# The retrieval block of a three-stage kernel, with VectorE's row additions, rankings and pick settling in another order

## The chip, the core and the metric

The kernel runs on one core of one Trainium2 chip. A core has five engines with a queue each: TensorE (PE in the profile, PEld for its weight loads), VectorE (DVE), ScalarE (ACT), GpSimd (POOL) and SyncE (SP, which issues most DMAs). The engines wait for one another through semaphores only. The metric is the device time of one execution in microseconds (us); the kernel before takes 2332.49 us (median of three runs, 2332.08 to 2333.42).

## The reference, cut to what matters

The input is `x` (8 x 512 x 256) and a context (8 x 64 x 256), in float32. Three stages each add to `x`: attention to the context, a retrieval of experts with product keys, and attention by the context to `x`; a linear layer follows. The change is inside the second stage, which is

```
q = (xn @ w_q.T)                      # batch-normalised rows
sim = einsum(q, keys)                 # 2 halves x 8 heads x 64 keys for each row
s, i = top_k(sim, 8)                  # of each half
all_scores = sx[..., :, None] + sy[..., None, :]      # 8 x 8 pairs
scores, pk = top_k(all_scores, 8)     # 8 experts of 4096 for each head
w_down, w_up = key_in[idx], key_out[idx]
o = gelu(einsum(x, w_down)) * softmax(scores)
x = x + einsum(o, w_up)
```

The kernel gathers nothing. It multiplies every row with all 4096 experts, takes the gelu of it all, multiplies that by a dense matrix of weights that is zero outside the picked experts, and multiplies the product with all 4096 rows of `key_out`.

## The kernel before, in words

`attend_context`, `retrieve_experts` and `attend_latents` run one after the other with a barrier between them. `retrieve_experts` treats the 4096 rows in 16 blocks of 256 rows; a block has two halves (t = 0 and 1) of 128 rows, one row to a partition. Each engine runs a written-out program: some work ahead of the loop, a loop over blocks whose body is that engine's function `turn`, and a last `turn` apart. The order inside a `turn` is fixed by hand; only semaphores tie the engines together.

For one block and half the work is this, with the names that the profile shows:

- *scores* (TensorE, L694, `b_x_norm`): similarity of the half's rows with all keys, into two PSUM banks. One pair of banks serves both halves, so the scores of a half wait until the half before has been read (`topk_read`).
- *rank_keys* (VectorE, L846 and L852): the eight best keys of each head and half, and where they are. *rank_pairs* (L857 to L871): the 64 sums, the best eight of them, `b_delta` (the differences to the best) and `b_coords` (their places). Its last instruction raises `topk_done`.
- *exps* (ScalarE, L800): the exponentials of `b_delta`. *place_picks* (GpSimd, L623 to L633): `b_hit`, from which the experts' numbers follow; it raises `map_done`.
- *settle* (VectorE, L876 to L890): the experts' numbers and softmax shares into `b_cat`, once `map_done` and `exp_done` are there; it raises `cat_ready`.
- *turn_picks* (TensorE, L713): three transposes of `b_cat` into a PSUM bank; *take_picks* (VectorE, L902 to L909) reads them.
- *one_hots* (VectorE, L920 and L933): one-hot rows in float16 in two parts, h = 0 and h = 1; each part lets TensorE start on half of *weights* (TensorE, L731, 128 matmuls for a block's half in 8 groups over 4 PSUM banks).
- *gate* (VectorE, L944): multiplies the gelus (`key_rows`) by each of the 8 groups and so gives their banks back.
- *down* (TensorE, L56 to L58): rows times `key_in` in 16 groups for the whole block, with the gelu of each group on ScalarE (L805); two PSUM banks, so a group waits for the gelu of the second group before it. *up* (TensorE, L740): 32 slices for each half, then *add_rows* (VectorE, L950), which adds to the rows that SyncE has loaded and later stores.

TensorE's `turn` before (L745 to L759) is down groups 0 to 7, turn_picks(0), down groups 8 to 15, weights(0), the next block's scores(0), turn_picks(1), 24 slices of up(0), weights(1), the other 8 slices of up(0), half of up(1), the next block's scores(1), the other half of up(1). VectorE's `turn` (L953 to L968) is settle(0), rank_pairs(1), take_picks(0), one_hots(0), gate(0), settle(1), take_picks(1), one_hots(1), gate(1), add_rows(0), then for the next block rank_keys(0), rank_pairs(0) and rank_keys(1), and add_rows(1). `b_coords`, `b_delta` and `b_expo` exist once and serve both halves.

## Time and profile before

| what | value |
|---|---|
| median of three runs | 2332.49 us |
| the profiled execution's own time | 2334.46 us |
| its span, first to last instruction | 2332.7 us |
| mean granted TensorE clock | 0.971 of full speed |
| TensorE busy | 2080.3 us, 89% of the span |
| VectorE busy | 1752.0 us, 75% |
| ScalarE busy | 749.6 us, 32% |
| GpSimd busy | 429.0 us, 18% |

In the page's picture of the span in 40 slices of 58 us, slices 5 to 24 or so are the retrieval stage, and its clock line gives the granted clock in tenths of full speed (9 is 0.9 or more):

```profile
PE   5658999999999999999999996899899899889987
DVE  5755887798788888888889885586685858676684
PEclk9877999999999999999999998999999999999999
```

The busy shares are means over stages with different limits. The retrieval stage is read below from the timeline of one of its blocks.

### The profile page before, as it was taken

The numbers are of one execution on the slowest core, as the hardware profiler recorded it, in microseconds if no ns is written. First come the engines' busy times: TensorE is split into PE (matmuls) and PEld (weight loads), VectorE is DVE, ScalarE is ACT, GpSimd is POOL, SyncE is SP. The second block draws the span as 40 slices with busy tenths as digits, with TensorE's granted clock in tenths as the row PEclk, the third lists the DMA queues.
The fourth block names the chain that finished last, engine by engine and source line by source line (L and its number), as shares of the span: only waits on it lengthen the run. The fifth ranks groups of instructions, "written<-read, shape, count | busy, mean of one in ns | idle before, by whom it ended". The sixth has DMA issues, their size and how long they took to land. (4 is left out here: it accounts for less than half of the span.)

```text
span 2332.7 us, 42050 instructions
## 1 busy us (share of the span) xinstructions
PE 2080.3 (89%) x14854; PEld 1731.0 (74%) x14854; DVE 1752.0 (75%) x5180; ACT 749.6 (32%) x1431; POOL 429.0 (18%) x438
## 2 busy tenths in 40 slices
PE   5658999999999999999999996899899899889987
PEld 4447788888888889888888885666676666767675
DVE  5755887798788888888889885586685858676684
ACT  4434022112211222012211220454554545454452
POOL 4323133212331133113311331100000000000000
PEclk9877999999999999999999998999999999999999
DMA  5450000000000000000000001000000000000000
GB/s 162 165 180 12 8 7 13 13 7 7 13 13 9 8 10 13 13 7 7 13 13 7 7 10 64 18 2 27 0 27 0 27 16 11 27 0 27 0 19 10
DMA packets 51147, 57.97 MB, mean 25 GB/s; under 512 B 4001, under 2 KB 46241, under 8 KB 51105
## 3 DMA queue, kind: packets, MB, share of 16 engines
q1 hardware_dynamic: 48928, 53.23, 7.1%
q10 hardware_dynamic: 2176, 4.19, 0.5%
q8 instruction: 24, 0.39, 0.1%
q14 instruction: 19, 0.15, 0.0%
HBM read 40.64 MB, written 16.78 MB: 25 GB/s over the span
## 5 line engine op out<-in xcount | busy, mean ns | idle before, releaser
L740 PE MATMUL b_bank<-key_up,key_rows 128*128 128x256 f32 x2048 | 452.4, 380 | 0.0
L740 PEld LDWEIGHTS b_bank<-key_up,key_rows 128*128 128x128 f32 x2048 | 388.1, 191 | 58.0 <-issue 7.2
L731 PE MATMUL b_bank<-b_weigh_v,b_hot_u 128*128 128x64 f16 x4096 | 250.5, 252 | 53.3 <-DVE key_rows L944 51.0
L56 PE MATMUL b_bank<-b_x_hi,b_key_lo 128*128 128x256 f32 x1024 | 290.7, 284 | 0.0
L731 PEld LDWEIGHTS b_bank<-b_weigh_v,b_hot_u 128*128 128x128 f16 x4096 | 241.9, 127 | 61.0 <-DVE b_weigh_v L933 58.0
L57 PE MATMUL b_bank<-b_x_lo,b_key_hi 128*128 128x256 f32 x1024 | 285.9, 279 | 0.0
L58 PE MATMUL b_bank<-b_x_hi,b_key_hi 128*128 128x256 f32 x1024 | 285.5, 279 | 0.0
L805 ACT ACTIVATE key_rows<-b_bank 128x512 f32<-128x512 f32 x256 | 153.3, 599 | 289.6 <-PE b_bank L58 289.6
L1450 ACT ACTIVATE c_probs<-c_score,c_nmax 128x576 f32<-128x576 f32 x256 | 189.0, 740 | 175.4 <-DVE c_nmax L1562 171.1
L800 ACT ACTIVATE b_expo<-b_delta 128x64 f32<-128x64 f32 x32 | 8.2, 257 | 670.9 <-DVE b_coords L871 670.8
L1562 DVE TENSOR_REDUCE c_nmax<-c_score 128x1 f32<-128x576 f32 x256 | 188.0, 753 | 24.5 <-PE c_score L58 24.0
L1273 PE MATMUL c_turn<-ident,c_probs 128*128 128x128 f32 (+1 forms) x1184 | 171.7, 276 | 32.8 <-ACT c_probs_t L1432 21.9
L933 DVE TENSOR_TENSOR b_weigh_v<-b_hot_v,b_part 64x1024 f16<-64x1024 f16 x256 | 198.5, 814 | 0.9
L56 PE MATMUL c_score<-c_k_hi,c_q_lo 128*128 128x288 f32 x512 | 167.7, 328 | 29.4 <-ACT c_probs L1450 27.9
L57 PEld LDWEIGHTS b_bank<-b_x_lo,b_key_hi 128*128 128x128 f32 x1024 | 192.6, 188 | 0.6 <-issue 0.2
L56 PEld LDWEIGHTS b_bank<-b_x_hi,b_key_lo 128*128 128x128 f32 x1024 | 192.5, 188 | 0.6 <-issue 0.2
L58 PEld LDWEIGHTS b_bank<-b_x_hi,b_key_hi 128*128 128x128 f32 x1024 | 192.5, 188 | 0.0
L1273 PEld LDWEIGHTS c_turn<-ident,c_probs 128*128 128x128 f32 (+1 forms) x1184 | 128.0, 135 | 75.2 <-issue 53.1
L944 DVE TENSOR_TENSOR key_rows<-key_rows,b_bank 128x512 f32<-128x512 f32 x256 | 162.4, 684 | 18.0 <-PE b_bank L731 16.1
L57 PE MATMUL c_score<-c_k_lo,c_q_hi 128*128 128x288 f32 x512 | 151.1, 295 | 0.0
L58 PE MATMUL c_score<-c_k_hi,c_q_hi 128*128 128x288 f32 x512 | 150.4, 294 | 0.0
L623 POOL CAST b_coords_f<-b_coords 128x128 f32<-128x128 uint32 x32 | 9.3, 291 | 757.7 <-DVE b_coords L871 757.7
(220 smaller groups left out, 3759.6 us busy)
## 6 DMA issues: line engine op xcount, KB each, us to landing
a_xa<-in_x_dram SPq DMA_DIRECT2D x8, 512.0 KB, 3.5
a_xr<-in_x_dram SPq DMA_DIRECT2D x8, 512.0 KB, 4.8
key_rows<-in_L_ffn_key_in_dram SPq DMA_DIRECT2D x8, 512.0 KB, 4.8
key_up<-in_L_ffn_key_out_dram SPq DMA_DIRECT2D x8, 512.0 KB, 5.8
x_rows<-a_x SPq DMA_DIRECT2D x8, 512.0 KB, 3.5
x_norm_t<-a_xt ACTq DMA_DIRECT2D x8, 512.0 KB, 2.8
b_x_raw<-x_norm_t SPq DMA_DIRECT2D x16, 256.0 KB, 2.7
b_x_rows<-x_rows SPq DMA_DIRECT2D x16, 256.0 KB, 2.6
```

The costliest lines, as they stand in the source:

```text
L56: pe.matmul(out, w_lo, x_hi, start=start, stop=False)
L57: pe.matmul(out, w_hi, x_lo, start=False, stop=False)
L58: return pe.matmul(out, w_hi, x_hi, start=False, stop=stop)
L623: pool.tensor_copy(coords_f[:, :, :], coords[:, :, :]).then_inc(picks_read.sem, 1)
L731: last = pe.matmul(o, hot_u[h][:, m, :], weigh_v[h][:, m, k, :, :], start=(k == 0), stop=(k == 1))
L740: last = pe.matmul(up_b[t][:, 0:D], gated[:, v, t * P:(t + 1) * P], key_up[:, v, :], start=(v == 0), stop=(v == NV - 1))
L805: act.activation(gated[:, 2 * g:2 * g + 2, :].rearrange("p v n -> p (v n)"), down_b[g % 2][:, :], ACT.Gelu) \
L933: last = dve.tensor_tensor(weigh_v[h][on, :, k, r, :].rearrange("p m (a b) -> p m a b", b=4), hot_v[on, :, :].rearrange("p m (a b) -> p m ...
L944: dve.tensor_tensor(g, g, w_b[q % BANKS][:, :].rearrange("p (v n) -> p v n", n=16), ALU.mult).then_inc(h_done.sem, 1)
L1273: last = pe.transpose(turn_bank(n)[0:w, t * P:(t + 1) * P], probs[hh % 2][:, t, fc * P:fc * P + w], ident[:, :])
L1450: act.activation(probs[hh % 2][:, t, :].rearrange("p (a n) -> p a n", a=2), score_v[k % 2], ACT.Exp, bias=nmax[:, k:k + 1], accum_out=sums ...
L1562: dve.tensor_reduce(out=nmax[:, k:k + 1], in_=score_v[k % 2], op=ALU.max, axis=AXXY, negate=True).then_inc(max_done.sem, 1)
```

## The change

VectorE's `turn` is now take_picks(0), one_hots(0), settle(1), gate(0), take_picks(1), one_hots(1), gate(1), then for the next block rank_keys(0) and rank_pairs(0), then add_rows(0), then rank_keys(1), rank_pairs(1) and settle(0) of the next block, then add_rows(1). So both halves' rankings, and the settling of the first half, are done one block ahead, and the row additions come behind rankings. The rankings of the first block, both halves, and its first settling stand ahead of the loop.

TensorE's turn_picks(0) moves from behind down group 7 to behind down group 2, turn_picks(1) moves ahead of the scores, and the second scores stand behind 8 slices of up(1) where 16 were. ScalarE takes both exponentials of the next block at the end of its `turn`, and GpSimd both place_picks. `b_coords`, `b_delta` and `b_expo` are doubled, `upper` gets a buffer of its own (`b_upper`) where it was laid over `b_coords`, and `cat_ready` is now also waited for by place_picks and exps, since `b_hit` and `b_expo` are reused across halves. The operations, their sizes and their number are the same. In the diff the hunk with the start values of semaphores is left out.

```diff
--- before.py
+++ after.py
@@ -538,16 +538,16 @@
         pairs = sb("b_pairs", [P, H, TOP, TOP])
         top = sb("b_top", [P, H, TOP])
         top_at = sb("b_top_at", [P, H, TOP], U32)
-        coords = sb("b_coords", [P, 2, PICKS], U32)
+        coords = [sb(f"b_coords{t}", [P, 2, PICKS], U32) for t in range(2)]
         coords_f = sb("b_coords_f", [P, 2, PICKS])
         at_f = sb("b_at_f", [P, 2, H, TOP])
         hit = sb("b_hit", [P, 2, H, TOP, TOP])
-        delta = sb("b_delta", [P, H, TOP])
-        expo = sb("b_expo", [P, H, TOP])
+        delta = [sb(f"b_delta{t}", [P, H, TOP]) for t in range(2)]
+        expo = [sb(f"b_expo{t}", [P, H, TOP]) for t in range(2)]
         total = sb("b_total", [P, H])
         share = sb("b_share", [P, H])
         expert = sb("b_expert", [P, 2, PICKS])
-        upper = coords[:, 0, :].bitcast(F32)
+        upper = sb("b_upper", [P, PICKS])
         cat = sb("b_cat", [P, 3, 2, PICKS])
         uv = sb("b_uv", [P, 2, PICKS, 4], F16)
         part = sb("b_part", [P, 2, PICKS, 4], F16)
@@ -559,13 +559,13 @@
         sims_done, topk_read = sig("b_sims", 2, 2), sig("b_topk_read", 2, 1)
         topk_done, map_done, exp_done = sig("b_topk", 2), sig("b_map", 2), sig("b_exp", 2)
         picks_read = sig("b_picks_read", 4, 2)
-        cat_ready, tr_done = sig("b_cat", 2), sig("b_tr", 2)
+        cat_ready, tr_done = sig("b_cat", 2, 2), sig("b_tr", 2)
         gen_ready, w_done = sig("b_gen", 4, 1), sig("b_w", 2 * GROUPS, GROUPS)
         h_done = sig("b_h", 2 * GROUPS, BANKS)
         down_done, gelu_done = sig("b_down", 16), sig("b_gelu", 16, 2)
         up_done, x2_done = sig("b_up", 2), sig("b_x2", 2, 2)
         rows_in, kept = sig("b_rows_in", 16), sig("b_kept", 32, 32)
-        DVE_FIRST, DVE_TURN = 5, 24
+        DVE_FIRST, DVE_TURN = 12, 24
         POOL_TILE = 5
         dve_own, pool_own = sig("b_dve_own"), sig("b_pool_own")
         block = own.enter_context(nc.Block())
@@ -620,7 +620,8 @@
             def place_picks(j, t, chain):
 
                 wait_apart(pool, topk_done.sem, topk_done.at(j, t + 1), passed.sem)
-                pool.tensor_copy(coords_f[:, :, :], coords[:, :, :]).then_inc(picks_read.sem, 1)
+                wait_apart(pool, cat_ready.sem, cat_ready.at(j, t), passed.sem)
+                pool.tensor_copy(coords_f[:, :, :], coords[t][:, :, :]).then_inc(picks_read.sem, 1)
                 pool.tensor_copy(at_f[:, :, :, :], best_at[:, :, :, :]).then_inc(picks_read.sem, 1)
                 pool.wait_ge(picks_read.sem, picks_read.at(j, 2 * t + 2))
                 for a in range(2):
@@ -642,16 +643,17 @@
                     .then_inc(xl_ready.sem, 1)
 
             def turn(j, more):
-                chain = Chain(pool, pool_own.sem, j * (2 * POOL_TILE) + POOL_TILE)
-                place_picks(j, 1, chain)
+                chain = Chain(pool, pool_own.sem, (j + 1) * (2 * POOL_TILE))
                 if more:
                     split_low(j + 1)
-                if more:
                     place_picks(j + 1, 0, chain)
-                assert chain.n == (2 * POOL_TILE if more else POOL_TILE), chain.n
+                    place_picks(j + 1, 1, chain)
+                assert chain.n == (2 * POOL_TILE if more else 0), chain.n
 
             split_low(0)
-            place_picks(0, 0, Chain(pool, pool_own.sem))
+            first = Chain(pool, pool_own.sem)
+            place_picks(0, 0, first)
+            place_picks(0, 1, first)
             with pool.Fori(0, BLOCKS - 1) as i:
                 turn(i, True)
             turn(BLOCKS - 1, False)
@@ -743,20 +745,20 @@
                     last.then_inc(up_done.sem, 1)
 
             def turn(i, more):
-                down(i, range(0, NV // 4))
+                down(i, range(0, 3))
                 turn_picks(i, 0)
-                down(i, range(NV // 4, NV // 2))
+                down(i, range(3, NV // 2))
                 weights(i, 0)
+                turn_picks(i, 1)
                 if more:
                     scores(i + 1, 0)
-                turn_picks(i, 1)
                 up(i, 0, range(0, 3 * NV // 4))
                 weights(i, 1)
                 up(i, 0, range(3 * NV // 4, NV))
-                up(i, 1, range(0, NV // 2))
+                up(i, 1, range(0, NV // 4))
                 if more:
                     scores(i + 1, 1)
-                up(i, 1, range(NV // 2, NV))
+                up(i, 1, range(NV // 4, NV))
 
             scores(0, 0)
             scores(0, 1)
@@ -797,7 +799,8 @@
 
             def exps(j, t):
                 act.wait_ge(topk_done.sem, topk_done.at(j, t + 1))
-                act.activation(expo[:, :, :], delta[:, :, :], ACT.Exp).then_inc(exp_done.sem, 1)
+                act.wait_ge(cat_ready.sem, cat_ready.at(j, t + 1 - 2))
+                act.activation(expo[t][:, :, :], delta[t][:, :, :], ACT.Exp).then_inc(exp_done.sem, 1)
 
             def gelus(j, groups):
                 for g in groups:
@@ -810,15 +813,15 @@
                 if more:
                     normalise(j + 1)
                 gelus(j, range(NV // 4, NV // 2))
-                exps(j, 1)
                 if more:
                     split_high(j + 1)
-                if more:
                     exps(j + 1, 0)
+                    exps(j + 1, 1)
 
             normalise(0)
             split_high(0)
             exps(0, 0)
+            exps(0, 1)
             with act.Fori(0, BLOCKS - 1) as i:
                 turn(i, True)
             turn(BLOCKS - 1, False)
@@ -864,11 +867,11 @@
                 for h in range(H):
                     last = dve.max_index(top_at[:, h, :], top[:, h, :], pairs[:, h, :, :].rearrange("p a b -> p (a b)"))
                 chain.link(last)
-                dve.tensor_tensor(delta[:, :, :], top[:, :, :], top[:, :, 0:1].to_broadcast([P, H, TOP]), ALU.subtract)
+                dve.tensor_tensor(delta[t][:, :, :], top[:, :, :], top[:, :, 0:1].to_broadcast([P, H, TOP]), ALU.subtract)
                 chain.wait()
                 flat = top_at[:, :, :].rearrange("p h k -> p (h k)")
-                dve.tensor_scalar(coords[:, 0, :], flat, 3, None, ALU.logical_shift_right)
-                dve.tensor_scalar(coords[:, 1, :], flat, 7, None, ALU.bitwise_and).then_inc(topk_done.sem, 1)
+                dve.tensor_scalar(coords[t][:, 0, :], flat, 3, None, ALU.logical_shift_right)
+                dve.tensor_scalar(coords[t][:, 1, :], flat, 7, None, ALU.bitwise_and).then_inc(topk_done.sem, 1)
 
             def settle(j, t, chain):
 
@@ -876,7 +879,7 @@
                 chain.link(dve.reduce_sum(expert[:, :, :].rearrange("p a b -> p (a b)"),
                                           hit[:, :, :, :, :].rearrange("p a h k i -> p (a h k) i"), axis=AXX))
                 dve.wait_ge(exp_done.sem, exp_done.at(j, t + 1))
-                chain.link(dve.reduce_sum(total[:, :], expo[:, :, :], axis=AXX))
+                chain.link(dve.reduce_sum(total[:, :], expo[t][:, :, :], axis=AXX))
                 chain.wait()
                 chain.link(dve.tensor_scalar(upper[:, :], expert[:, 1, :], float(NV), None, ALU.is_ge))
                 chain.link(dve.reciprocal(share[:, :], total[:, :]))
@@ -887,7 +890,7 @@
                 dve.scalar_tensor_tensor(cat[:, 1, :, :], upper[:, :].unsqueeze(1).to_broadcast(twice), -float(NV),
                                          expert[:, 1, :].unsqueeze(1).to_broadcast(twice), ALU.mult, ALU.add)
                 for k in range(2):
-                    last = dve.scalar_tensor_tensor(cat[:, 2, k, :].rearrange("p (h k) -> p h k", h=H), expo[:, :, :], SHARE_SCALE,
+                    last = dve.scalar_tensor_tensor(cat[:, 2, k, :].rearrange("p (h k) -> p h k", h=H), expo[t][:, :, :], SHARE_SCALE,
                                                     share[:, :].unsqueeze(2).to_broadcast([P, H, TOP]), ALU.mult, ALU.mult)
                 last.then_inc(cat_ready.sem, 1)
 
@@ -951,28 +954,31 @@
                     .then_inc(x2_done.sem, 1)
 
             def turn(i, more, chain):
-                settle(i, 0, chain)
-                rank_pairs(i, 1, chain)
                 take_picks(i, 0, chain)
                 chain.wait()
                 one_hots(i, 0, chain)
+                settle(i, 1, chain)
                 gate(i, 0)
-                settle(i, 1, chain)
                 take_picks(i, 1, chain)
                 chain.wait()
                 one_hots(i, 1, chain)
                 gate(i, 1)
+                if more:
+                    select(i + 1, 0, chain)
                 add_rows(i, 0)
                 if more:
-                    rank_keys(i + 1, 0, chain)
-                    rank_pairs(i + 1, 0, chain)
-                    rank_keys(i + 1, 1, chain)
+                    select(i + 1, 1, chain)
+                    settle(i + 1, 0, chain)
                 add_rows(i, 1)
 
+            def select(j, t, chain):
+                rank_keys(j, t, chain)
+                rank_pairs(j, t, chain)
+
             first = Chain(dve, dve_own.sem)
-            rank_keys(0, 0, first)
-            rank_pairs(0, 0, first)
-            rank_keys(0, 1, first)
+            select(0, 0, first)
+            select(0, 1, first)
+            settle(0, 0, first)
             assert first.n == DVE_FIRST, first.n
             with dve.Fori(0, BLOCKS - 1) as i:
                 chain = Chain(dve, dve_own.sem, i * DVE_TURN + DVE_FIRST)
```

On VectorE, in the body of the loop over blocks, what stands between the second part of one_hots(0) and gate(0) was, before:

```order
L920 TENSOR_TENSOR b_hot_u<-b_ramp,b_uv 128x4096
L47 REGISTER_ALU
L933 TENSOR_TENSOR b_weigh_v<-b_hot_v,b_part 64x32x32 x4
L940 REGISTER_ALU
L942 REGISTER_ALU
L944 TENSOR_TENSOR key_rows<-key_rows,b_bank 128x32x16
```

and is now:

```order
L923 TENSOR_TENSOR b_hot_u<-b_ramp,b_uv 128x4096
L47 REGISTER_ALU
L936 TENSOR_TENSOR b_weigh_v<-b_hot_v,b_part 64x32x32 x4
L878 REGISTER_ALU
L879 TENSOR_REDUCE b_expert<-b_hit 128x128
L882 TENSOR_REDUCE b_total<-b_expo 128x8
L47 REGISTER_ALU
L884 TENSOR_SCALAR b_upper<-b_expert 128x64
L885 RECIPROCAL b_share<-b_total 128x8
```

The settling of the second half (`b_expert` to `b_cat`) has come between them; before, it stood behind gate(0).

At the end of VectorE's loop body, where one block hands over to the next, stood before, from the last instruction of rank_pairs(0) to the branch:

```order
L871 TENSOR_SCALAR b_coords<-b_top_at 128x64
L64 REGISTER_ALU
L846 MAX b_best<-b_bank 128x8 x16
L848 REGISTER_ALU
L64 REGISTER_ALU
L852 MAX_INDEX b_best_at<-b_best,b_bank 128x8 x16
L950 SCALAR_TENSOR_TENSOR b_x_rows<-b_bank,b_x_rows 128x256
```

and now, from the last instruction of rank_pairs(1):

```order
L874 TENSOR_SCALAR b_coords<-b_top_at 128x64
L878 REGISTER_ALU
L879 TENSOR_REDUCE b_expert<-b_hit 128x128
L882 TENSOR_REDUCE b_total<-b_expo 128x8
L47 REGISTER_ALU
L884 TENSOR_SCALAR b_upper<-b_expert 128x64
L885 RECIPROCAL b_share<-b_total 128x8
L47 REGISTER_ALU
L888 SCALAR_TENSOR_TENSOR b_cat<-b_expert,b_upper 128x128
L890 SCALAR_TENSOR_TENSOR b_cat<-b_upper,b_expert 128x128
L893 SCALAR_TENSOR_TENSOR b_cat<-b_expo,b_share 128x64 x2
L953 SCALAR_TENSOR_TENSOR b_x_rows<-b_bank,b_x_rows 128x256
```

Ahead of the last row addition there now stand rank_pairs(1) and settle(0) besides rank_keys(1).

On TensorE, in the loop body, from the scores' semaphore on to the second weights stood before:

```order
L690 REGISTER_ALU
L691 ISA
L694 MATMUL b_bank<-b_score_w,b_x_norm 128x512 x4
L713 MATMUL b_bank<-ident,b_cat 128x128 x3
L740 MATMUL b_bank<-key_up,key_rows 128x256 x24
L722 REGISTER_ALU
L731 MATMUL b_bank<-b_weigh_v,b_hot_u 128x2x32 x64
```

and now:

```order
L713 REGISTER_ALU
L715 MATMUL b_bank<-ident,b_cat 128x128 x3
L692 REGISTER_ALU
L693 ISA
L696 MATMUL b_bank<-b_score_w,b_x_norm 128x512 x4
L740 REGISTER_ALU
L742 MATMUL b_bank<-key_up,key_rows 128x256 x24
L724 REGISTER_ALU
L733 MATMUL b_bank<-b_weigh_v,b_hot_u 128x2x32 x64
```

The transposes of the second half's picks have changed places with the next block's first scores.

## Rows read from the trace of the kernel before

**Rows 1.** Windows: stretch, its us, then busy us (instructions) of PE, PEld, DVE, ACT, POOL, then PE clock.

```profile
672.63:748.28 75.65, 72.42 (x600) 64.80 (x598) 63.63 (x222) 14.15 (x24) 19.76 (x17) 1.00 0.03 10
632.00:637.00 5.00, 5.00 (x56) 4.76 (x53) 3.22 (x6) 0.00 (x0) 0.00 (x0) 0.66 0.00 0
```

**Rows 2.** Waits of 228 to 1400 us: waiter, releaser, total us, times, longest.

```profile
PEld b_bank L731 <- DVE b_weigh_v L933: 58.0, 32, 2.6
```

**Rows 3.** Timeline of TensorE, one block: start, us, engine, line, operation, [idle before <-releaser].

```profile
679.35 0.47 PE L56 MATMUL b_bank<-b_x_hi,b_key_lo 128*128 128x256 f32 x1
...
690.75 0.49 PE L713 MATMUL b_bank<-ident,b_cat 128*128 128x128 f32 x3
...
702.39 3.75 PE L731 MATMUL b_bank<-b_weigh_v,b_hot_u 128*128 128x64 f16 x64
708.50 3.73 PE L731 MATMUL b_bank<-b_weigh_v,b_hot_u 128*128 128x64 f16 x64 [2.36 <-DVE key_rows L944]
712.04 3.68 PE L694 MATMUL b_bank<-b_score_w,b_x_norm 128*128 128x512 f32 x8
...
715.88 10.53 PE L740 MATMUL b_bank<-key_up,key_rows 128*128 128x256 f32 x48
726.25 3.74 PE L731 MATMUL b_bank<-b_weigh_v,b_hot_u 128*128 128x64 f16 x64
730.86 3.73 PE L731 MATMUL b_bank<-b_weigh_v,b_hot_u 128*128 128x64 f16 x64 [0.88 <-DVE key_rows L944]
734.40 10.61 PE L740 MATMUL b_bank<-key_up,key_rows 128*128 128x256 f32 x48
```

**Rows 4.** Timeline of TensorE: up(1)'s second half in blocks 0 and 14, weights in another block.

```profile
291.01 7.07 PE L740 MATMUL b_bank<-key_up,key_rows 128*128 128x256 f32 x32
...
631.23 5.36 PE L731 MATMUL b_bank<-b_weigh_v,b_hot_u 128*128 128x64 f16 x64 [2.50 <-DVE key_rows L944]
...
1358.50 7.07 PE L740 MATMUL b_bank<-key_up,key_rows 128*128 128x256 f32 x32
```

**Rows 5.** Timeline of VectorE, from the end of one block into the next ones.

```profile
662.91 2.19 DVE L846 MAX8 b_best<-b_bank 128x8 f32<-128x64 f32 x16
...
668.45 0.67 DVE L857 TENSOR_TENSOR b_pairs<-b_best 128x512 f32<-128x512 f32 x1
...
672.95 2.20 DVE L846 MAX8 b_best<-b_bank 128x8 f32<-128x64 f32 x16 [0.43 <-PE b_bank L694]
...
681.54 1.22 DVE L876 TENSOR_REDUCE b_expert<-b_hit 128x128 f32<-128x1024 f32 x1 [1.37 <-POOL b_hit L633]
...
683.94 0.69 DVE L857 TENSOR_TENSOR b_pairs<-b_best 128x512 f32<-128x512 f32 x1
...
691.28 0.68 DVE L902 CAST b_uv<-b_bank 64x512 f16<-64x512 f32 x1 [3.26 <-PE b_bank L713]
...
707.66 4.40 DVE L944 TENSOR_TENSOR key_rows<-key_rows,b_bank 128x512 f32<-128x512 f32 x7
```

**Rows 6.** Timeline of ScalarE at the same handover between blocks.

```profile
672.55 0.26 ACT L800 ACTIVATE b_expo<-b_delta 128x64 f32<-128x64 f32 x1 [44.68 <-DVE b_coords L871]
672.94 1.28 ACT L805 ACT_TABLE_LOAD   x1
681.15 0.60 ACT L805 ACTIVATE key_rows<-b_bank 128x512 f32<-128x512 f32 x1 [6.92 <-PE b_bank L58]
```

**Rows 7.** Instructions of line L933: duration in ns as min/median/max.

```profile
L933 DVE TENSOR_TENSOR b_weigh_v<-b_hot_v,b_part x256: 672/684/1787, 237.3 to 1414.4; 64x1024 f16<-64x1024 f16 x128
```

**Rows 8.** Timeline of TensorE ahead of the loop and in block 0.

```profile
210.77 6.21 PE L694 MATMUL b_bank<-b_score_w,b_x_norm 128*128 128x512 f32 x8 [5.93 <-DVE b_best_at L852]
...
254.78 3.68 PE L694 MATMUL b_bank<-b_score_w,b_x_norm 128*128 128x512 f32 x8
```

**Rows 9.** Timeline of TensorE in the last block, weights(1) and what follows.

```profile
1412.69 7.31 PE L731 MATMUL b_bank<-b_weigh_v,b_hot_u 128*128 128x64 f16 x128
1419.81 17.51 PE L740 MATMUL b_bank<-key_up,key_rows 128*128 128x256 f32 x80
```

More of the change, by code:

```diff
@@ L610, in _ @@
             pool.wait_ge(consts.sem, 2)
-            for s in (xn_ready, xl_ready, sims_done, topk_read, picks_read, gen_ready, w_done, h_done, gelu_done, x2_done,
+            for s in (xn_ready, xl_ready, sims_done, topk_read, picks_read, cat_ready, gen_ready, w_done, h_done, gelu_done, x2_done,
                       kept):
```

## The prediction

> **What bounds the kernel now.** I read the windows view first. In one block of the retrieval stage TensorE is busy 72.42 of 75.65 us, VectorE 63.63, ScalarE and GpSimd far less [rows 1]. So TensorE bounds the block, and only its 3.2 us of idle time can be won. The view of waits says where they are: TensorE's weight loads of *weights* sit 58.0 us behind VectorE's one-hot rows, 32 times, so 3.6 us in each of the 16 blocks [rows 2]. The timeline shows the two places. Measured as t from the block's first down matmul at 679.35, weights(0) starts at t = 23.0 and stops for 2.36 us before its second half, weights(1) stops for 0.88 us at the same place [rows 3]. VectorE is late with one_hots(0): its gate, which follows it, starts only at 707.66, t = 28.3 [rows 5]. It could not begin take_picks(0) before 691.28, and had waited 3.26 us for the transposes that stand behind down group 7, at t = 11.4 [rows 3, 5]. Before that it did settle(0) and rank_pairs(1).
>
> The stop costs more than itself in some blocks. Where it was 2.50 us, the next 64 matmuls took 5.36 us in place of 3.73 [rows 3, 4], and the granted clock of that stretch is 0.66 of full speed [rows 1]: part of it ran at the lower of the two levels, 1.2 GHz and not 2.4. So up(1)'s second half of blocks 0 and 14, 14 blocks apart, stand at 291.01 and 1358.50 us [rows 4]: 1067.49 / 14 = 76.25 us per block, 0.6 above the undisturbed one.
>
> **The change part by part.**
>
> *TensorE's period without the two stops.* 75.65 - 2.36 - 0.88 = 72.41. A stopped group of 64 also ends with a tail that an unbroken run overlaps: 128 unbroken take 1419.81 - 1412.69 = 7.12 us [rows 9], two groups of 64 without their wait 3.75 + 3.54 = 7.29 [rows 3]. Twice 0.17 less gives **72.1 us**. Nothing else in TensorE's turn changes in number or kind. Whether it is reached hangs on VectorE, so I follow the new order through with durations of the rows, t being 0 again at the first down matmul.
>
> *Front of the block.* Eight down groups take 11.4 [rows 3], one 1.425. turn_picks(0) stands at t = 4.3, and needs settle(0), now done in the block before (below). take_picks(0) starts some 0.5 later (690.75 to 691.28), at 4.8; with one_hots(0) it took 707.66 - 691.28 = 16.4 [rows 5], so it ends at 21.2, and TensorE asks for the second half at 23.0 + 3.6 = 26.6: the 2.36 us go, with 5.4 to spare. Then settle(1), 683.94 - 681.54 = 2.4 [rows 5], ends at 23.6. The first gate cannot start before TensorE's first group of weights, one of eight in 7.12, at 23.9. So the settling put ahead of the gate costs nothing. gate(0) follows TensorE and ends about 0.8 behind weights(0), at 31.0.
>
> *Middle.* weights(0) ends at 30.2. turn_picks(1) finds `b_cat` ready since 23.6. Transposes and scores take 3.8, up's 24 slices 10.4 [rows 3], so weights(1) starts at 44.4 and asks for its second half at 48.0. take_picks(1) and one_hots(1) run from 31.0 to at most 47.4. The 0.88 us go too.
>
> *The handover.* This is where the work taken from the front lands. weights(1) ends at 51.5, gate(1) at 52.3. rank_keys takes 668.45 - 662.91 = 5.5 [rows 5] and frees the scores' banks at 57.9; TensorE wants them at 58.4, behind 16 slices of up (6.9): a margin of 0.5. rank_pairs takes 672.55 - 668.45 = 4.1 [rows 5, 6], to 62.0, and add_rows(0) 0.4. The scores of the second half are done at 62.2; rank_keys(1) and rank_pairs(1) end at 72.0. settle(0) wants GpSimd's picks, which come 681.54 - 672.55 = 9.0 behind `b_coords` [rows 5, 6], at 71.0: no wait. It ends at 74.4, in the next block t = 2.3, and turn_picks(0) asks at 4.3: a margin of 2.0. place_picks(1) starts then and is done at 11.3, wanted at 21.2.
>
> ScalarE is tighter. Its second exponential now stands at t = 72.0, and the gelu table follows, 672.94 + 1.28 - 672.55 = 1.67 later [rows 6], at t = 1.6 of the next block. The first gelu is wanted at 681.15 - 679.35 = 1.8 [rows 3, 6], and TensorE stops only at group 2, at 2.85, if that gelu isn't done (0.60 long). So `b_coords` may come 0.7 us late before TensorE feels it. What it is hidden by is the first two down groups; without them each us would be a us of TensorE.
>
> *What the traces of before don't show* is rank_pairs beside place_picks. The nearest row is VectorE's L933, 684 ns as a rule and 1787 at most [rows 7]: an operation that meets GpSimd can lose 1.1. From below the bound is 0, since rank_keys(1), which does run there, takes 2.20 against 2.19 for its 16 maxima [rows 5]. One such loss would cost 1.1 - 0.7 = 0.4 a block, 6 us in 15. I take 0: the rows at that very place are the nearer ones. The Trainium skill (SBUF — State Buffer, section "SBUF: two separate sides") says that VectorE and GpSimd share a port pair held for a whole instruction, and that on VectorE's side operations with two SBUF inputs contend too. The L933 row agrees (it has two). By that rule the addition in rank_pairs(1), which has two, may lose that time where the maxima did not, and the sum would be 2278 rather than 2272.
>
> *Blocks 1 to 14:* 14 x 72.1 = 1009.4 against 1067.49, **58.1 us less**.
>
> *Block 0 loses.* Ahead of the loop stand now both rankings and both exponentials. The first half's second scores end at 217.0 [rows 8]; the ranking takes 9.6 (662.91 to 672.55), so the last exponential is at 226.7, the gelu table is there at 228.4, the first gelu done at 229.0. TensorE does two down groups to 219.5 and waits 9.5 us; after 5.93 idle, 8 matmuls took 6.21 in place of 3.68 [rows 3, 8], so I add 2.5 at the low clock. 229.05 + 2.5 + 14 groups (19.95) + transposes 0.25 = 251.75, plus 7.12 for weights(0) = 258.9, where scores began at 254.78 [rows 8]: 4.1 later. Then weights(1) is 1.0 shorter: **3.1 us more**; 0.6 if no clock is lost.
>
> *The last block* has no next scores. Before, weights(1) and up's last 80 matmuls stand at 1412.69 and 1419.81 [rows 9], the latter 54.6 behind the block's first down matmul (1358.50 + 6.72 for 32 matmuls of up, as 672.63 to 679.35). After: weights(0) ends at 30.2, up's 24 slices at 40.9; one_hots(1) runs from 31.0 for 14.2 (16.4 less two losses of 1.1), to 45.2, so the second half waits 0.8 and up starts at 48.8: **5.8 us less**.
>
> Sum: -58.1 + 3.1 - 5.8 = -60.8. The profiled execution took 2334.46, so 2273.7; its span is 2332.7 and 1.8 lies around it, unchanged. The median of before is 2332.49, 2.0 lower; from it, 2271.7. I forecast **2272 us**.
>
> **The rivals.**
>
> *A new, smaller wait at the handover.* The margins there are 0.5, 0.7 and 2.0. If rank_pairs(1) loses 1.1 twice (its addition, then the differences) to GpSimd, the table comes 2.2 late, TensorE waits 1.5 at down group 2, 15 times 1.5 = 22: 2294; with one loss 2278. For it: the L933 row, and place_picks(0) runs from 62.1 to 71.0, over rank_pairs(1) from 67.9. Against it: rank_keys(1) loses nothing in the same company [rows 5], and a VectorE operation that starts first needn't wait.
>
> *A late settle(1) takes the place of the stop.* If place_picks(1) were held up by one_hots(0) throughout, it would have 5.6 of its 9.0 done at 7.9 and end at 21.2 + 3.4 = 24.6, settle(1) at 27.0, the first gate at 27.7, where TensorE's fifth group asks at 26.6: 1.1 a block, 16 x 1.1 = 18 us, 2290. Against it: in the front of the old block the two ran side by side as well, and settle(1) was never what weights waited for [rows 2].
>
> *Slower.* All of it turns if the handover is late in every block. If each of GpSimd's six operations in place_picks(0) held VectorE once by 1.1, `b_coords` would come 6.6 late, TensorE idle 5.9 and lose 2.5 at the low clock: 72.1 + 8.4 = 80.5 a block, 14 x (80.5 - 76.25) = 60 more, less 2.7 at the ends: 2390. It decides from the point where idle and lost clock pass 76.25 - 72.1 = 4.15, about 3.5 us of lateness. Against it: rank_keys(1) beside place_picks, 2.20 and 2.19 [rows 5].
>
> *No change:* the stop only moves to turn_picks(0). It stands 7.1 us earlier, and would have to find settle(0) 6 us later than worked out, for which no row speaks: 2332.
>
> **How the numbers follow.** The forecast has 75 in 100, the handover 14, the late settle(1) 6, slower 3, no change 2. The forecast's own range is 2267 to 2278: block 0 between 0.6 and 5 us more, the period within 0.2, 15 times. The range takes in the first two rivals for the most part: 2264 to 2291. A measurement of this kernel can tell about 0.2%, 4.7 us, from no change. Faster by more: 0.75 + 0.14 + 0.06 = 0.95; the same 0.02; slower 0.03.
>
> **What would show it.** In the new trace: up's second half from block to block 72.1 apart; no idle before weights in either half, and the clock at 1.00 throughout the stage; VectorE's wait for transposes still there, now at t = 4.8; a TensorE idle of some 9 us near 220 in block 0. Idle before down group 2 in each block would show the first rival, idle inside weights(0) the second, idle before turn_picks(0) the last two. A period above 72.6 makes the prediction wrong in its main step, whatever the total.

## The result and the profile after

The change takes 2272.84 us (median of 4 runs, 2269.02 to 2273.31) beside 2332.95 for the kernel before in the same series: ratio 0.9739, 95% interval 0.9722 to 0.9755, 60.1 us less. In two later series it took 2271.87 (ratio 0.9739, 0.9726 to 0.9752) and 2270.85 (0.9732, 0.9718 to 0.9745). The profiled execution took 2272.99 and its span is 2271.3.

The windows view of the profile after, with the columns of [rows 1]: 1000 us of the stage's steady blocks, and the place in block 0 where TensorE now waits.

```profile
300.00:1300.00 1000.00, 1000.00 (x8342) 899.33 (x8341) 881.71 (x3055) 196.59 (x322) 261.71 (x234) 1.00 0.04 11
218.00:230.00 12.00, 2.85 (x25) 2.65 (x23) 11.31 (x81) 1.64 (x3) 6.00 (x5) 0.76 0.00 0
230.00:236.00 6.00, 5.45 (x31) 5.45 (x32) 2.52 (x8) 1.80 (x4) 4.78 (x6) 0.63 0.00 1
```

TensorE is busy for all 1000 us at full clock, where it was busy 72.42 of 75.65 [rows 1]. A block now has nothing but TensorE's own work in it.

TensorE's timeline of the change: the start of the stage; the run of up with the block's end in blocks 0 and 14, 14 blocks apart as in [rows 4], each with the next block's first down matmul; between them the front of one block; and the last block's end.

```profile
201.75 3.67 PE L696 MATMUL b_bank<-b_score_w,b_x_norm 128*128 128x512 f32 x8 [1.87 <-DVE b_key_lo L838]
...
291.21 10.52 PE L742 MATMUL b_bank<-key_up,key_rows 128*128 128x256 f32 x48
301.39 0.47 PE L56 MATMUL b_bank<-b_x_hi,b_key_lo 128*128 128x256 f32 x1
...
589.11 0.47 PE L56 MATMUL b_bank<-b_x_hi,b_key_lo 128*128 128x256 f32 x1
...
612.04 7.32 PE L733 MATMUL b_bank<-b_weigh_v,b_hot_u 128*128 128x64 f16 x128
619.17 0.52 PE L715 MATMUL b_bank<-ident,b_cat 128*128 128x128 f32 x3
...
1298.27 10.52 PE L742 MATMUL b_bank<-key_up,key_rows 128*128 128x256 f32 x48
1308.44 0.47 PE L56 MATMUL b_bank<-b_x_hi,b_key_lo 128*128 128x256 f32 x1
...
1357.62 17.51 PE L742 MATMUL b_bank<-key_up,key_rows 128*128 128x256 f32 x80
```

The 128 matmuls of weights(0) are one unbroken run, where [rows 3] has two of 64 with 2.36 us between. The period is (1298.27 - 291.21) / 14 = 71.93 us, against 76.25 before: 14 blocks take 1007.06 for 1067.49, 60.4 less.

The view of waits of the change, 228 to 1380 us (waiter, releaser, total us, times, longest):

```profile
DVE key_rows L947 <- PE b_bank L733: 70.4, 248, 1.7
DVE b_uv L905 <- PE b_bank L715: 38.7, 16, 3.5
PE b_bank L56 <- ACT key_rows L808: 9.7, 1, 9.7
PE b_bank L742 <- DVE key_rows L947: 0.4, 1, 0.4
PE b_bank L733 <- DVE key_rows L947: 0.4, 1, 0.4
```

The 32 waits of [rows 2] are gone. VectorE now waits for TensorE, in its gates and for the transposes; TensorE waits once for 9.7 us in block 0 and twice for 0.4 in the last one.

At the handover into the block at 589.11, VectorE's two additions of rank_pairs (first half, then second), settle(0) behind them, and then the picks taken and the first gate, in the change:

```profile
574.88 0.67 DVE L860 TENSOR_TENSOR b_pairs<-b_best 128x512 f32<-128x512 f32 x1
...
584.80 0.77 DVE L860 TENSOR_TENSOR b_pairs<-b_best 128x512 f32<-128x512 f32 x1
...
588.87 1.21 DVE L879 TENSOR_REDUCE b_expert<-b_hit 128x128 f32<-128x1024 f32 x1
...
594.03 0.68 DVE L905 CAST b_uv<-b_bank 64x512 f16<-64x512 f32 x1 [2.35 <-PE b_bank L715]
...
609.59 1.22 DVE L879 TENSOR_REDUCE b_expert<-b_hit 128x128 f32<-128x1024 f32 x1
...
613.15 0.69 DVE L947 TENSOR_TENSOR key_rows<-key_rows,b_bank 128x512 f32<-128x512 f32 x1 [1.07 <-PE b_bank L733]
```

ScalarE's timeline at the same place, to be read against [rows 6]:

```profile
588.99 0.26 ACT L803 ACTIVATE b_expo<-b_delta 128x64 f32<-128x64 f32 x1 [9.77 <-DVE b_coords L874]
589.38 1.28 ACT L808 ACT_TABLE_LOAD   x1
590.90 0.60 ACT L808 ACTIVATE key_rows<-b_bank 128x512 f32<-128x512 f32 x1 [0.24 <-PE b_bank L58]
```

The addition beside GpSimd takes 0.77 for 0.67. ScalarE waits 0.24 for TensorE, so the gelu table is in time.

### The profile page after: what moved, and what is told of

It is laid out like the page before. It is cut to its first block and busy times, and to the rows that moved or that the text cites. A ratio compares the mean times of both kernels' runs of the same rounds, so it can differ in the third digit from the quotient of the medians.

```text
span 2271.3 us, 42151 instructions
## 1 busy us (share of the span) xinstructions
PE 2065.6 (91%) x14854; PEld 1720.4 (76%) x14854; DVE 1746.8 (77%) x5180; ACT 755.4 (33%) x1437; POOL 423.8 (19%) x438
## 5 line engine op out<-in xcount | busy, mean ns | idle before, releaser
L733 PE MATMUL b_bank<-b_weigh_v,b_hot_u 128*128 128x64 f16 x4096 | 234.3, 247 | 0.4 <-DVE key_rows L947 0.4
L733 PEld LDWEIGHTS b_bank<-b_weigh_v,b_hot_u 128*128 128x128 f16 x4096 | 230.1, 124 | 3.6 <-issue 0.5
L947 DVE TENSOR_TENSOR key_rows<-key_rows,b_bank 128x512 f32<-128x512 f32 x256 | 175.5, 687 | 70.6 <-PE b_bank L733 70.4
L1568 DVE TENSOR_REDUCE c_nmax<-c_score 128x1 f32<-128x576 f32 x256 | 187.7, 751 | 24.5 <-PE c_score L58 23.9
L936 DVE TENSOR_TENSOR b_weigh_v<-b_hot_v,b_part 64x1024 f16<-64x1024 f16 x256 | 182.0, 749 | 0.9
L923 DVE TENSOR_TENSOR b_hot_u<-b_ramp,b_uv 128x4096 f16<-128x4096 f16 x64 | 152.3, 2380 | 0.0
```

The source lines that it names most:

```text
L733: last = pe.matmul(o, hot_u[h][:, m, :], weigh_v[h][:, m, k, :, :], start=(k == 0), stop=(k == 1))
L923: return dve.tensor_tensor(out.rearrange("p m (a b) -> p m a b", b=4), ramp[:, 0:n].rearrange("p (a b) -> p a b", b=4).unsqueeze(1).to_bro ...
L936: last = dve.tensor_tensor(weigh_v[h][on, :, k, r, :].rearrange("p m (a b) -> p m a b", b=4), hot_v[on, :, :].rearrange("p m (a b) -> p m ...
L947: dve.tensor_tensor(g, g, w_b[q % BANKS][:, :].rearrange("p (v n) -> p v n", n=16), ALU.mult).then_inc(h_done.sem, 1)
L1568: dve.tensor_reduce(out=nmax[:, k:k + 1], in_=score_v[k % 2], op=ALU.max, axis=AXXY, negate=True).then_inc(max_done.sem, 1)
```

## The experiments

Theory: TensorE's two stops per block are VectorE's lateness, the early transposes remove the first, turn_picks(1) ahead of the scores removes the second, and the handover holds with 0.7 us to spare. Rivals: one part does it all, settling ahead of the gate does nothing, or the handover has no slack or plenty. The first four kernels ran in one series (before: 2333.21), the next two in another, beside the change (before: 2332.8). The diffs are cut to the lines that carry each edit.

**The early transposes alone.** The kernel before, with turn_picks(0) behind down group 5:

```
-                down(i, range(0, NV // 4))
+                down(i, range(0, 6))
                 turn_picks(i, 0)
```

> The kernel before with one edit on TensorE: turn_picks(0) behind down group 5 where it stood behind group 7. Theory (the transposes' place held VectorE back, and the rest of the change serves the second stop and the handover): take_picks(0) starts at t = 9.1, one_hots(0) ends at 25.4, the 2.36 us stop goes and with it the low clock, the 0.88 us stop stays: 73.1 us a block against 76.25, 14 x 3.15 = 44 less, 2.5 less in the last block, nothing in block 0: 2286 us (2283 to 2290). Rival (the early settling and ranking is what gains): the front of VectorE's block is as long as before, 2333 us.

Measured: 2302.91 us (2300.84 to 2307.87), ratio 0.9867, 0.9851 to 0.9884. About half of the gain comes from this alone, 17 us less than expected. VectorE's one-hot rows of the first half, and TensorE's weights, in this kernel:

```profile
752.21 1.77 DVE L920 TENSOR_TENSOR b_hot_v<-b_ramp,b_uv 128x1024 f16<-128x1024 f16 x1 [0.23 <-DVE b_part L909]
753.91 3.16 DVE L920 TENSOR_TENSOR b_hot_u<-b_ramp,b_uv 128x4096 f16<-128x4096 f16 x1
756.99 4.00 DVE L933 TENSOR_TENSOR b_weigh_v<-b_hot_v,b_part 64x1024 f16<-64x1024 f16 x4
761.03 0.69 DVE L920 TENSOR_TENSOR b_hot_v<-b_ramp,b_uv 128x1024 f16<-128x1024 f16 x1
761.64 2.29 DVE L920 TENSOR_TENSOR b_hot_u<-b_ramp,b_uv 128x4096 f16<-128x4096 f16 x1
763.84 2.59 DVE L933 TENSOR_TENSOR b_weigh_v<-b_hot_v,b_part 64x1024 f16<-64x1024 f16 x4
...
767.29 3.73 PE L731 MATMUL b_bank<-b_weigh_v,b_hot_u 128*128 128x64 f16 x64 [0.71 <-DVE key_rows L944]
789.65 3.73 PE L731 MATMUL b_bank<-b_weigh_v,b_hot_u 128*128 128x64 f16 x64 [0.87 <-DVE key_rows L944]
...
842.36 3.73 PE L731 MATMUL b_bank<-b_weigh_v,b_hot_u 128*128 128x64 f16 x64 [1.89 <-DVE key_rows L944]
```

In this old order place_picks(1) runs on GpSimd at that time: the first three rows are 1.08, 0.87 and 1.41 us longer than the same three operations behind it. That leaves a stop of 0.71 where none was expected, in blocks 1 to 7 of this execution. With the 0.87 in weights(1) and two tails it makes the period 71.93 + 0.71 + 0.87 + 0.3 = 73.8 (73.96 in the trace, where 73.1 was expected). In blocks 8 to 14 the one-hot rows lose some 1.2 us more beside GpSimd, the stop is 1.89, and the period 75.07. This execution is the slowest of the four, 2307.87; how the blocks of the other three divide is not known. Transposes still earlier in this order could give at most the 0.52 us that VectorE waits for them here, since rank_pairs(1) keeps it busy until then: for more, settling and rankings have to move out of the block's front.

**The early transposes undone.** The change, with turn_picks(0) back behind group 7:

```
-                down(i, range(0, 3))
+                down(i, range(0, NV // 4))
                 turn_picks(i, 0)
```

> The changed kernel with turn_picks(0) put back behind down group 7. Theory: take_picks(0) starts at t = 11.9, one_hots(0) ends at 26 to 27, settle(1) at 28.6, the first gate at 29.3, where TensorE asks for its bank at 26.6: 2.8 us of stop in weights(0), 0.17 of tail, the low clock in a third of the blocks: 75.4 a block against 71.9, 2317 without lost clock and 2325 with it. Rival (early settling alone is what gains): 2273 us.

Measured: 2371.82 us (2367.10 to 2375.60), ratio 1.0164, 1.0145 to 1.0184: slower than the kernel before. TensorE's second half of weights(0), and the window of that run:

```profile
804.50 6.53 PE L733 MATMUL b_bank<-b_weigh_v,b_hot_u 128*128 128x64 f16 x64 [3.61 <-DVE key_rows L947]
...
804.50:811.00 6.50, 6.50 (x66) 6.50 (x67) 3.70 (x6) 0.00 (x0) 0.00 (x0) 0.55 0.00 0
```

The stop itself came as expected, 3.61 us. The clock I had counted for only a third of the blocks: behind that stop it is granted at 0.55, nearly all of the run at the lower level of 1.2 GHz, and 64 matmuls take 6.53 instead of 3.73. Of the 15 blocks that stop so, the first keeps the full clock, the second loses it for part of the run (5.36), and the others are like this one. 3.6 + 2.8 + 0.2 = 6.6 a block, 15 times, is 99 us, and 2371.82 - 2272.84 is 99.0; the first two blocks lose less, and the last one, which stops for 2.52 and takes 5.36, about makes up for them. So the other parts without the early transposes are worth less than nothing: settling ahead of the gate adds its 2.5 us to a chain that is still late.

**Scores ahead of turn_picks(1), as before.** The rest of the change kept:

```
-                turn_picks(i, 1)
                 if more:
                     scores(i + 1, 0)
+                turn_picks(i, 1)
```

> The changed kernel with the next block's first scores ahead of turn_picks(1) again. Theory: the transposes come 3.5 us later, take_picks(1) starts at t = 34.3, one_hots(1) ends at 48.2, the first gate at 48.9, TensorE asks at 47.9: the stop of weights(1) is back at 0.9 to 1.0, with its tail 1.05 a block: 2273 + 16 = 2289 us, weights(0) without a stop. Rival (settle(1) ahead of gate(0) is what took the second stop away): 2273 us.

Measured: 2288.82 us (2287.09 to 2290.93), ratio 0.9812, 0.9795 to 0.9828, as expected. TensorE's weights in this kernel:

```profile
761.61 7.32 PE L733 MATMUL b_bank<-b_weigh_v,b_hot_u 128*128 128x64 f16 x128
...
787.55 3.73 PE L733 MATMUL b_bank<-b_weigh_v,b_hot_u 128*128 128x64 f16 x64 [0.87 <-DVE key_rows L947]
```

weights(0) stays whole and the second stop of [rows 3] is back, with no other trace of the edit: this swap alone removes it.

**Settling behind the gate.** The change, with settle(1) where it was:

```
-                settle(i, 1, chain)
                 gate(i, 0)
+                settle(i, 1, chain)
```

> The changed kernel with settle(1) behind gate(0) again. Theory: b_cat of the second half comes at t = 33.4, TensorE's transposes stand at 30.2 and hold TensorE for 3.3 us in each block; weights(1) then has no stop: 75.2 a block, 2273 + 49 = 2322 us, up to 2358 if the low clock follows each of these stops. Rival (settle(1) may stand on either side): 2273 us.

Measured: 2353.53 us (2349.91 to 2355.08), ratio 1.0084, 1.0067 to 1.0100: also slower than before. TensorE behind weights(0) in this kernel, then the window of that stretch:

```profile
796.49 0.90 PE L715 MATMUL b_bank<-ident,b_cat 128*128 128x128 f32 x3 [3.18 <-DVE b_cat L893]
797.18 6.27 PE L696 MATMUL b_bank<-b_score_w,b_x_norm 128*128 128x512 f32 x8
...
796.50:803.30 6.80, 6.80 (x12) 3.23 (x13) 5.69 (x8) 0.00 (x0) 0.00 (x0) 0.55 0.00 0
```

With the picks settled only behind the gate, turn_picks(1) ahead of the scores waits 3.18 us, and these scores lose clock in 12 of the 15 blocks: 4.6 to 6.3 us instead of the 3.60 of the first three. That puts the time near the upper end expected. Settling first is thus not an addition to the swap but its condition.

**A later handover.** The change, with 16 more maxima (some 2.2 us) in rank_pairs of the second half:

```
+                for r in range(2 * t):
+                    for h in range(H):
+                        dve.max(spare[:, r, h, :], pairs[:, h, :, :].rearrange("p a b -> p (a b)"))
                 for h in range(H):
                     last = dve.max(top[:, h, :], pairs[:, h, :, :].rearrange("p a b -> p (a b)"))
```

> The changed kernel with 16 more maxima of 64 elements in rank_pairs(1), written to a spare buffer: some 2.2 us more on VectorE between rank_keys(1) and b_coords, the output is unchanged. Theory (0.7 us of slack between b_coords and down group 2, by way of the gelu table): TensorE stops 1.5 us before group 2 in each of 15 blocks, 22 more, and 2 in block 0: 2297 us, up to 2305 if the clock falls in a third of the blocks. Rival (VectorE is hidden at the handover, 8 us of free time a block): 2275 us.

Measured: 2297.89 us (2295.62 to 2300.22), ratio 0.9849, 0.9833 to 0.9864, against 2271.87 for the change beside it. The view of waits of this kernel, 300 to 1300 us:

```profile
PE b_bank L56 <- ACT key_rows L809: 16.8, 14, 1.4
```

TensorE now stops once in each block at the down groups, for the gelu, 16.8 / 14 = 1.2 us, and the blocks are 528.56 - 455.00 = 73.56 apart, 1.63 more than the change's; block 0 waits 12.15 where it waited 9.70. The 16 maxima take 2.12 us, so 0.5 of it stays hidden: there is slack, and not much, as the 0.7 of the prediction says.

**Block 0 mended, first attempt.** There the change loses time, since both exponentials stand ahead of the first gelu. The change, with block 0's second exponential behind that block's gelus, settle(0) of block 0 ahead of rank_pairs(1), and turn_picks(0) behind group 4 in all blocks:

```
             select(0, 0, first)
-            select(0, 1, first)
+            rank_keys(0, 1, first)
             settle(0, 0, first)
+            rank_pairs(0, 1, first)
```

> The changed kernel with block 0 mended: ScalarE's turn of block 0 written apart, with the second half's exponential behind that block's gelus, settle(0) of block 0 ahead of rank_pairs(1) of block 0, and turn_picks(0) of every block behind down group 4 where it stood behind group 2. Theory: the 9.7 us stop in block 0 becomes 2 to 3 us at the transposes and 3 us inside weights(0), weights(0) of block 0 ends at 253 to 254 where it ended at 259.5; other blocks as they are, since take_picks(0) then starts at t = 7.6 and settle(1) ends at 26, just before the first gate is asked for: 2266.5 us (2264 to 2269). Rival (with the transposes later the stop in weights(0) comes back in every block): 2273 us or more.

Measured: 2272.35 us (2269.83 to 2272.78), ratio 0.9740, 0.9727 to 0.9753: nothing won, against 5 expected. TensorE in block 0 of this kernel:

```profile
243.47 3.75 PE L733 MATMUL b_bank<-b_weigh_v,b_hot_u 128*128 128x64 f16 x64
251.76 6.13 PE L733 MATMUL b_bank<-b_weigh_v,b_hot_u 128*128 128x64 f16 x64 [4.54 <-DVE key_rows L949]
```

weights(0) starts 8.9 us earlier than in the profile after (252.38), waits 4.54 for VectorE, and runs on at the low clock. TensorE's waiting only moved: in the opening VectorE's chain is the bound. Most of the 4.54 is time that its one-hot rows lose beside GpSimd, whose place_picks(1) now runs there: three groups take 4.89, 1.68 and 3.65 where 2.59, 0.69 and 2.59 are usual, 4.35 more. In the steady blocks weights(0) still has no stop, so behind group 4 the transposes come early enough.

**Block 0 in the old order, and with earlier scores.** One kernel writes block 0's turn apart in the order of the kernel before and starts the loop at block 1; a second one also lets the opening's second scores go to two free banks, so that they need not wait for the first ranking. They ran beside the change (2270.85):

```
-            with pe.Fori(0, BLOCKS - 1) as i:
+            turn(0, True, True)
+            with pe.Fori(1, BLOCKS - 1) as i:
                 turn(i, True)
```

```
-            scores(0, 1)
+            scores(0, 1, bank[2:4])
```

> The change from block 1 on, but block 0's turn written apart in the order of the kernel before (first half's picks behind group 7, second half's placed behind the first half's gate, scores ahead, both exponentials behind block 0's gelus). Theory (the 3.3 us that block 0 lost come from the new order alone, which there has nothing to hide behind): 3.3 us less than the change, 2268.5 (2266 to 2271), block 0 ending 96.0 us after the stage's start. Rival (the loss comes with the doubled buffers, or the first steady block behind it loses it again): as the change, 2272. The steady blocks stay at 71.93 us.

> As the kernel before it, and the second half's scores of block 0 go to two other PSUM banks, so that TensorE need not wait for the first half's ranking before them and VectorE's chain in the opening starts some 2.5 us earlier. Theory (the opening is bound by VectorE's chain): 2.4 us less again, 2266 (2263 to 2269). Rival (the stops ahead of the weights take it back, as when settling was moved forward there): 2268.5.

Measured: the old order in block 0 2268.34 us (2267.50 to 2270.19), ratio 0.9724, 0.9711 to 0.9737. By medians it is 2.5 us under the change, but the runs overlap with the change's (2268.24 to 2273.20). The traces say the same: from the stage's first scores to the start of block 0's run of 48 matmuls of up there are 286.01 - 199.44 = 86.6 us, against 291.21 - 201.75 = 89.5 in the change: 2.9 less, where 3.3 were expected. With earlier scores 2267.71 us (2266.39 to 2270.61), ratio 0.9722, 0.9708 to 0.9735: not told apart from it. VectorE's opening in the first of these kernels, then in the second:

```profile
215.63 2.20 DVE L855 MAX8 b_best<-b_bank 128x8 f32<-128x64 f32 x16 [2.65 <-PE b_bank L696]
...
222.13 1.22 DVE L885 TENSOR_REDUCE b_expert<-b_hit 128x128 f32<-128x1024 f32 x1 [0.88 <-POOL b_hit L634]
```

```profile
213.37 2.19 DVE L856 MAX8 b_best<-b_bank 128x8 f32<-128x64 f32 x16
...
222.62 1.22 DVE L886 TENSOR_REDUCE b_expert<-b_hit 128x128 f32<-128x1024 f32 x1 [3.64 <-POOL b_hit L634]
```

The stage starts at 199.44 in one and 199.93 in the other, so settle(0) starts 22.69 us into it in both. VectorE ranks 2.75 us earlier and then waits 2.76 longer for GpSimd's picks. The expectation was wrong on the bound: behind VectorE stands GpSimd, and the 2.4 us were never on the path.

## Why the prediction held, and where it did not

**The main sum held.** Predicted 2272, in the change's own series 2272.84. Its steps, in the order of the prediction:

- *The period*, predicted 72.1, is 71.93; 14 blocks gave 60.4, not 58.1. The term that was too small is what a stop costs beside itself: 75.65 - 71.93 = 3.72 is 2.36 + 0.88 + 0.48, where I took 0.34. weights(0) alone gives 0.16 of it, (712.04 - 702.39) - 2.36 = 7.29 [rows 3] against 619.17 - 612.04 = 7.13, and weights(1) of the same blocks 0.15, (734.40 - 726.25) - 0.88 = 7.27 [rows 3] against 640.45 - 633.33 = 7.12. The rest is spread over the block.
- *The front.* With t from 589.11: take_picks(0) at 4.9 (predicted 4.8), one_hots(0) done and settle(1) begun at 20.5 (21.2), first gate at 24.0 (23.9). But "5.4 to spare" was wrong. The weights' second half waits not only for its one-hot rows but for the gate that frees its bank, which [rows 3] name, and settle(1) now stands ahead of that. With the transposes back behind group 7, VectorE took its picks 7.0 us later (t = 11.9 for 4.9) and TensorE stopped 3.61: some 3 us were to spare, not 5.4. The late-settle rival had that chain right; the margin in the main sum left it out.
- *The handover.* Second exponential at t = 71.8 (588.99 less the start 517.18, one period before; predicted 72.0), table loaded at t = 1.6 of the next block (1.6). The lock that I bounded at 1.1 us cost the addition in rank_pairs 0.1. GpSimd's rows say why (spans on GpSimd are rough): the operation that the addition at 584.80 met had 0.22 of its 1.07 us left, and the next one then took 1.70 where 1.50 is usual. The one-hot rows of the first experiment, which have two inputs as well, met more and lost 0.9 to 1.4.

```profile
583.95 1.07 POOL L629 TENSOR_TENSOR b_hit<-b_coords_f,b_ramp 128x512 f32<-128x512 f32 x1
585.22 1.70 POOL L632 TENSOR_SCALAR b_hit<-b_hit 128x512 f32<-128x512 f32 x1 [0.20 <-POOL b_hit L629]
...
597.50 1.76 POOL L632 TENSOR_SCALAR b_hit<-b_hit 128x512 f32<-128x512 f32 x1 [0.20 <-POOL b_hit L629]
597.83 2.70 DVE L923 TENSOR_TENSOR b_hot_u<-b_ramp,b_uv 128x4096 f16<-128x4096 f16 x1
```

The Trainium skill (SBUF — State Buffer, section "SBUF: two separate sides") says that of a VectorE operation with two SBUF inputs and a GpSimd operation that reads SBUF, whichever starts first has the shared port pair until its instruction ends. The first two rows agree with that as far as they go: the addition lost 0.10, within the 0.22 that was left of the other's instruction, where I had bounded the loss by 1.1, the largest of [rows 7]. The last two don't: the one-hot operation at 597.83 lost only 0.42 (2.70, where 2.28 is usual), though GpSimd's operation beside it had 597.50 + 1.76 - 597.83 = 1.43 left. So in these rows what is left of the other's instruction bounds the loss, and is not always lost whole.

- *Block 0*, predicted 3.1 more: TensorE waits 9.70 ahead of down group 2 (predicted 9.5), with 0.63 of the clock behind it. From the stage's start to the next block's first down matmul it takes 301.39 - 201.75 = 99.6, against 297.73 - 201.16 = 96.6 before: 3.1 more.
- *The last block*, predicted 5.8 less, is 1357.62 - 1308.44 = 49.2 to the start of up's last 80 matmuls, against 54.6: 5.4 less. The 0.8 us of wait came in two parts, 0.4 ahead of up and 0.4 in weights(1).

Together -60.4 + 3.1 - 5.4 = -62.7, and the stage began 0.6 later; the spans differ by 61.4. The 0.7 left over lies behind the retrieval stage: from the start of up's last 80 matmuls to the end of the span there are 2271.3 - 1357.62 = 913.7, against 2332.7 - 1419.81 = 912.9 [rows 9]; why is not known. That the total came within 1 us of the forecast is thus in part luck: the stage gained 62.7 where 60.8 was worked out, and 1.3 of that was lost ahead of the stage and behind it.

**What the experiments' expectations missed.** Three did: the early transposes alone (collisions with GpSimd), the transposes undone (the low clock), and block 0's mending with its follow-up (the chain behind the chain). A handover so late that TensorE stops for some 3 us would have cost nearly twice its stop, which is an estimate from the 3.18 us stop of the settling experiment and the up to 2.7 us of clock behind it. The stops of 1.5 and 1.1 us by which the first two rivals were priced are nearer to the 1.2 us of the late handover, where the granted clock stayed at 1.00.

Not tried by themselves are the rankings and the settling of the first half a block ahead, and the row additions behind rankings. What the runs show of them is that the transposes behind group 2 find `b_cat` ready.

## What to carry to other kernels

When the bound engine stops for a moment in each turn, follow the chain of the engine that it waits for through a whole turn, and ask for each moved piece where it lands and with what slack; here the parts gain 60 us together, and with the early transposes or the early settling of the second half taken back the kernel is slower than it was. A stop of TensorE is not priced by its length alone, so a small lateness that looks harmless should be tried before it is built upon. An order that is right for the steady turn can be wrong for the first, where nothing stands ahead to hide work behind.

## What the runs showed of the hardware

The low clock does not follow every stop of TensorE alike, and the stop's length alone does not decide. After stops of 0.71, 0.87 and 1.89 us no row of the steady blocks shows it. In the kernel before, the steady blocks stop for 2.36 to 2.50 us ahead of the second half of weights(0); behind most of these stops the next 64 matmuls take 3.73, and in every third block (402.57, 631.23 [rows 4], 859.83 and so on) part of them runs at the lower level, though stops of the same length elsewhere leave the clock whole:

```profile
402.57 5.36 PE L731 MATMUL b_bank<-b_weigh_v,b_hot_u 128*128 128x64 f16 x64 [2.50 <-DVE key_rows L944]
...
479.87 3.73 PE L731 MATMUL b_bank<-b_weigh_v,b_hot_u 128*128 128x64 f16 x64 [2.50 <-DVE key_rows L944]
```

In the experiments, after 3.18 the next matmuls lost clock in 12 of 15 blocks and after 3.61 in 14 of 15, at most for 2.7 and 2.8 us, at a granted clock of 0.55. The blocks that lost none were the first ones. What decides between the blocks was not found out.

VectorE beside GpSimd lost between nothing and 2.4 us in a group of operations: 0.1 in the addition of rank_pairs, 1.08 in one operation of the one-hot rows (1.77 for 0.69), 2.38 in four of them (4.97 for 2.59, blocks 8 to 14 of the first experiment). GpSimd loses too: beside the one-hot rows of the change one of its multiplications (L634) took 2.33, where 1.29 is usual.
